# Scores of two head groups issued together, on alternating halves of the array rows

**Profile.** How to read it: one execution, slowest core, us unless ns; L and a number is a source line. 1 busy time by engine, 2 the same in 40 slices (tenths; PEclk the granted TensorE clock), 3 DMA queues, 4 the chain that set the end, 5 groups by cost and what they waited for, 6 DMA issues and landing times.

```text
span 372.1 us, 9450 instructions
## 1 busy us (share of the span) xinstructions
PE 336.7 (90%) x2589; PEld 251.8 (68%) x2589; DVE 311.3 (84%) x1367; ACT 230.9 (62%) x685; POOL 140.4 (38%) x254
## 2 busy tenths in 40 slices
PE   5897999999698999999999999999999999999961
PEld 4834555556467777777877778776777777777851
DVE  2697787887788999899899999999999899999740
ACT  2333321214456787877778787787877778786841
POOL 0020211203641434547264463734447364463222
PEclk9999999999859999999999999999999999999986
DMA  6914000000000000000000000000000000000000
GB/s 175 244 46 116 0 0 0 0 0 3 0 1 2 2 9 3 8 0 7 0 7 7 0 7 0 7 7 0 7 0 7 0 7 7 0 7 0 9 7 7
DMA packets 12657, 6.59 MB, mean 18 GB/s; under 512 B 3508, under 2 KB 12236, under 8 KB 12644
## 3 DMA queue, kind: packets, MB, share of 16 engines
q1 hardware_dynamic: 12644, 6.43, 6.6%
HBM read 5.36 MB, written 1.06 MB: 17 GB/s over the span
## 4 chain that ended last, share of the span: by engine, by line
DVE 40%; PE 38%; issue 14%; ACT 3%; DMA 2%; DVEq 2%; POOL 1%; SPq 1%; POOLq 0%; ACTq 0%
PE bk L432 11%; DVE ssb L1081 8%; PE bq L481 5%; DVE k L1150 4%; PE bk L443 3%; DVE ss L1143 3%; PE bq L363 3%; DVE qh L1181 3%; PE bk L341 3%; DVE pTl L1109 3%; DVE nm L1093 3%; PE bk L344 2%; PE bk L456 2%; DMA rows<-in_p_rows 2%; DVE gs L966 1%
## 5 line engine op out<-in xcount | busy, mean ns | idle before, releaser
L1352 POOL TENSOR_TENSOR biasm<-bias,maskb 128x512 f32<-128x512 f32 x64 | 80.1, 1270 | 7.8 <-DVE mx L1081 7.6
L718 ACT ACTIVATE pr<-ssb,nm 128x128 f32<-128x128 f32 x256 | 81.4, 393 | 0.0
L432 PEld LDWEIGHTS bk<-kT,qT 64*128 64x128 f32 x512 | 63.4, 194 | 19.5 <-DVE mx L1081 9.9
L432 PE MATMUL bk<-kT,qT 64*128 64x128 f32 x512 | 75.5, 292 | 0.5 <-ACT kT L772 0.4
L1081 DVE CUSTOM_DVE_ANT_0 ssb<-bk,biasm 128x128 f32<-128x128 f32 x256 | 59.0, 286 | 9.6 <-issue 6.0
L1109 DVE TENSOR_TENSOR pTl<-bk,pTh 128x512 f16<-128x512 f32 x64 | 43.8, 684 | 0.9 <-ACT pTh L725 0.7
L725 ACT ACTIVATE pTh<-bk 128x512 f16<-128x512 f32 x64 | 38.0, 593 | 8.6 <-PE bk L443 8.6
L443 PE MATMUL bk<-const,pr 128*128 128x128 f32 x256 | 40.3, 280 | 0.3 <-ACT pr L718 0.3
L443 PEld LDWEIGHTS bk<-const,pr 128*128 128x128 f32 x256 | 28.4, 141 | 13.0 <-issue 5.3
L672 ACT ACTIVATE gs<-bk 128x512 f32<-128x512 f32 x20 | 11.9, 595 | 37.6 <-PE bk L341 36.6
L467 PE MATMUL bq<-wq,xnb 128*128 128x512 f32 x64 | 35.2, 636 | 0.0
(11 more groups left out here) (220 smaller groups left out, 703.8 us busy)
## 6 DMA issues: line engine op xcount, KB each, us to landing
xa<-in_x SPq DMA_DIRECT2D x4, 256.0 KB, 4.9
biasr<-relbias_scratch SPq DMA_DIRECT2D x4, 256.0 KB, 4.2
out<-ores SPq DMA_DIRECT2D x16, 64.0 KB, 1.6
wq<-in_L_cond_Wq SPq DMA_DIRECT2D x1, 512.0 KB, 3.9
wo<-in_L_cond_Wout SPq DMA_DIRECT2D x1, 512.0 KB, 4.8
rows<-in_p_rows SPq DMA_DIRECT2D x1, 304.0 KB, 6.5
wg<-in_L_cond_w_gate SPq DMA_DIRECT2D x1, 256.0 KB
wu<-in_L_cond_w_up SPq DMA_DIRECT2D x1, 256.0 KB
```

The source lines that it names most:

```text
L432: last = mm(SB[g % 2][:, i * T:(i + 1) * T], qT[half, HG * (g // 2) + i, :], kT[half, :], start=True, stop=True)
L718: last = fn(pr[:, g % 2, i, :], ssb[:, g % 2, i, :], ACT.Exp, bias=nm[:, HG * g + i:HG * g + i + 1])
L1352: g_.tensor_tensor(biasm[:, hs, :], bias[:, hs, :], maskb[:, bass.ds(m, 1), :].to_broadcast([128, HG, T]), ALU.add).then_inc(g_bias, 1)
```

**Old kernel.**

- timed runs, median (lowest to highest): 374.28 us (373.16 to 375.97)
- profiled execution, span from first to last instruction: 372.1 us
- TensorE matmul busy: 336.7 us, 90%
- TensorE weight load busy: 251.8 us, 68%
- VectorE busy: 311.3 us, 84%
- ScalarE busy: 230.9 us, 62%
- GpSimd busy: 140.4 us, 38%
- score matmuls (L432), 512 instructions: 75.5 us busy, mean 292 ns
- their weight loads, 512 instructions: 63.4 us busy, mean 194 ns
- mean granted TensorE clock: 0.973 of full speed

**Computes.**

```python
q = (xn @ Wq).reshape(b, n, HEADS, DIM_HEAD).transpose(0, 2, 1, 3)
kv = xn @ Wkv
...
q = l2norm(q) * q_scale
k = l2norm(k) * k_scale
sim = jnp.einsum('bhid,bjd->bhij', q, k) * SCALE
...
sim = sim + attn_bias                # a causal and a key mask follow
...
attn = jax.nn.softmax(sim, axis=-1)
out = jnp.einsum('bhij,bjd->bhid', attn, v)
out = out.transpose(0, 2, 1, 3).reshape(b, n, HEADS * DIM_HEAD)
return ln(out @ Wout, g_out)
```

**Modification.**

`scores` takes a half instead of a group, and issues two groups in turn, head by head, lower rows into bank 0 and upper rows into bank 1. It waits until VectorE has read both banks. A step calls it twice instead of four times. The other engines are as they were.

```diff
@@ -417,21 +417,25 @@
 
             SB, PTB, OB, MB, XB = (bk[0], bk[1]), bk[2], bk[3], bk[4], bk[5]
 
-            def scores(m, g):
-                if not live(m):
-                    return
-
-                if g < 2:
+            def scores(m, half):
+
+
+                if not live(m):
+                    return
+
+                if half == 0:
                     pe.wait_ge(c_kT, m + 1)
                 else:
                     pe.wait_ge(c_qT, 2 * m + 2)
-                if later(m) or g >= 2:
-                    pe.wait_ge(e_s, 4 * m + g - 1)
-                half = slice(D * (g % 2), D * (g % 2) + D)
+                if later(m) or half == 1:
+                    pe.wait_ge(e_s, 4 * m + 2 * half)
                 for i in range(HG):
-                    last = mm(SB[g % 2][:, i * T:(i + 1) * T], qT[half, HG * (g // 2) + i, :], kT[half, :],
-                              start=True, stop=True)
-                last.then_inc(t_s, 1)
+                    for r in range(2):
+                        rows_r = slice(D * r, D * r + D)
+                        last = mm(SB[r][:, i * T:(i + 1) * T], qT[rows_r, HG * half + i, :], kT[rows_r, :],
+                                  start=True, stop=True)
+                        if i == HG - 1:
+                            last.then_inc(t_s, 1)
 
             def probs_T(m, g):
                 if not live(m):
@@ -537,7 +541,6 @@
                 probs_T(n, 0)
                 values(p, 3)
                 queries(x, 1)
-                scores(n, 3)
                 keys_values(x)
                 outputs_T(p, 1)
                 null_weights_T(p)
@@ -553,10 +556,9 @@
                 values(n, 1)
                 scores(x, 0)
                 queries_T(x, 1)
-                scores(x, 1)
                 values(n, 2)
                 probs_T(n, 3)
-                scores(x, 2)
+                scores(x, 1)
 
             def normalised_T(g, bank):
                 pe.wait_ge(m_xn, g + 2)
@@ -596,7 +598,6 @@
 
             normalised_T(NG - 1, XB)
             scores(0, 1)
-            scores(0, 2)
             step(0)
             pe.wait_ge(one["v_nvw"], 1)
             step(1)
```

**Estimate beforehand.** In a batch of 16.0 us TensorE and VectorE were taken to hand the critical path to each other. 1.12 + 0.25 - 0.64 = 0.73 us a batch, times 15, made it 11 us slower: 385 us, range 371 to 397.

**Outcome.** Slower: a run takes 3.1% more time than it did.

The changed kernel takes 387.23 us (385.36 to 393.18), the kernel before 375.12 us (373.16 to 377.27) beside it. The ratio is 1.031, with a 95% interval of 1.026 to 1.035; the execution of 393.18 us was a slow one, with a granted clock of 0.937, and is left out of the ratio. The profiled execution has a span of 385.2 us.

The account below looks back on a forecast made before the run.

Parts of the forecast that it names:

- 1.12 us for the bank: Group 2, issued at 201.25 us, must as half of a pair also await bank 1, read until 202.37: 1.12 us later.
- a pair longer than one group: A pair of score groups on TensorE was taken as 1.4 us against 1.16 for one group: 0.25 us more.
- 0.64 us gained by the first pair: The first pair shortens what stands before VectorE's row sums; at most their wait of 0.64 us a batch is gained.
- The middle of the step: The group no longer issued mid-step saves TensorE 1.16 us where VectorE has no wait to lose; no credit in the sum.
- The way to the other side: TensorE catches up before VectorE's row sums, only 0.64 us a batch gained remains: 364 us; faster by over 1%, chance 0.21.

Follow-up runs that it names:

- the second pair alone: Kernel before, with groups 2 and 3 issued as an alternating pair that waits for both banks, groups 0 and 1 in their old places: 397.44 us, ratio 1.064.
- the wait alone: Kernel before, with group 2 made to wait until VectorE has read both banks, no pairs and no alternation: 401.35 us, ratio 1.071.
- the first pair alone: Kernel before, with groups 0 and 1 issued as an alternating pair, groups 2 and 3 as and where they were: 371.76 us, ratio 0.992.

**Why the prediction was right.**

The forecast was 385 us, slower, between 371 and 397 us; the kernel took 387.23 us against 375.12 us.

**The main cause is the second pair's wait for both banks.** Group 2 used to wait only for bank 0, which VectorE had read 1.04 us before TensorE came to it (at 200.21 us, against 201.25), so that it cost no idle time. As half of a pair it also needs bank 1, and TensorE, which works through its list in order, stands idle for 1.36 us ahead of it in a batch. The output transposes, the next queries, the probability transposes and the values behind it start late, and VectorE meets that at the row sums of group 3, where it had no time to spare. In the kernel before, with nothing changed but that wait, TensorE was idle for 1.19 us at the same place, a batch grew from 16.02 to 17.30 us and the kernel took 401.35 us, ratio 1.071 (1.064 to 1.078). In the changed kernel, with the output transposes moved into the idle stretch and both pairs and both waits kept, a batch fell from 16.56 to 16.16 us and the time to 378.96 us.

**The sum had the right parts, with sizes that were off.** The forecast was 1.12 us for the bank, 0.25 us for a pair longer than one group, less 0.64 us gained by the first pair: 0.73 us a batch. The wait for the bank alone delayed group 2 by 1.26 us (4.96 against 3.70 us after the batch's first scores): 1.12 us until VectorE is through with bank 1, and 0.14 us from there to TensorE's start (215.68 to 215.82 us), which the forecast left out. The pair was not longer at all, 1.16 us for eight heads as for four. The first pair let VectorE start on group 1 0.72 us sooner. That is 1.26 - 0.72 = 0.54 us, which is by how much later group 2 was issued in the changed kernel, and the growth of a batch at full clock (16.02 to 16.56 us). The forecast took the first pair's gain from the wait that VectorE loses, as 10.2 us over 16 batches, 0.64 us each. But 16 is the number of waits in a window of 230 us, some 14 batches; the wait in a batch is 0.68 us. It did vanish at the row sums of group 2, but a wait of 0.52 us appeared at those of group 3. What makes the gain count is that the second pair's wait ends 0.72 us sooner: with the second pair alone a batch took 17.29 us, with both pairs 16.56.

**The total agrees better than its parts.** Fifteen batches at 0.54 us are 8.1 us, and 12.1 us were measured. The two profiled executions are 13.1 us apart, 1.7 us of it before the first scores, 10.9 us from there to the first scores of the last batch, and 0.6 us behind. The changed kernel had its clock at half from 27.2 to 34.0 us, in code that the change does not touch, where the kernel before had 1.00; and the batch from 203.67 us took 18.17 us, 1.6 us more than its neighbours, with the clock at 0.53 in the window from 208 to 210 us, just after TensorE had been idle. At about the same mean clock the difference is smaller: three runs of the kernel before with 0.955 took 377.5 to 377.8 us, one of the changed kernel with 0.956 took 387.02 us. The forecast did not speak of the clock. Its 0.73 us, times 15, came to 11 us, so a term sized too high stood in for one that was left out, and that the total fits so well is luck. Whether the idle stretch brings these half clock stretches about stays open: the kernel with the second pair alone had an idle stretch of 1.19 us in each batch and, after the first, no batch with a fallen clock; the one with the wait alone had the same idle stretch and four such batches.

**The alternation worked.** With the two groups of each pair issued one after the other, in the same places and with the same waits, eight heads took 1.71 us instead of 1.16, a batch took 17.20 us instead of 16.56, and the kernel took 400.98 us in its single run. So the change holds a real gain on TensorE, and the wait takes more than it gives. In the Trainium skill, the page "TensorE: Matmul & The Clock Gate", section "Part 3: Packing small matmuls — row/col tiling", says that where a matmul fills only part of the array, several can run at the same time on different tiles of it. The trace agrees, with sixteen score matmuls in the 1.16 us of eight.

**The middle of the step was rightly called worthless.** The forecast gave no credit for the group that is no longer issued in the middle of the step, 1.16 us of TensorE's time. With the second pair alone, which takes it out, a batch is 17.29 us; with the wait alone, which leaves it in, 17.30 us.

**The way to the other side was mispriced.** The forecast said that if only the first pair's gain were left, the kernel would end at 364 us, by 0.64 us in each batch. With the first pair alone it took 371.76 us, ratio 0.992 (0.988 to 0.996), and a batch 15.86 us. The step that failed is to count a wait that VectorE loses as time that the batch gains. VectorE started 0.72 us sooner on group 1 and came to a tiny instruction, the one that works on that group's row maxima (128x4 elements, called the maxima here), and met there a GpSimd instruction of 1.28 us over 128x512 elements, the mask addition, which held it until its own end: 1.21 us for the maxima instead of 0.47. With the first pair alone and GpSimd's instruction cut to 128x4 elements the maxima took 0.15 us. Even so a batch fell only to 15.81 us and the time to 370.07 us, since TensorE's wait for ScalarE's copy of the queries (0.61 us) and the next GpSimd instruction came to bind in its place. In the Trainium skill, the page "SBUF — State Buffer", section "Summary: rules for kernel authors", says that where VectorE has two SBUF inputs while GpSimd reads SBUF, the second to issue blocks until the first is done. The trace agrees: the maxima have both inputs in SBUF, and in the kernel before GpSimd's instruction starts at 202.16 us, the maxima at 202.98 us, and they end at 203.43 and 203.45 us. In the changed kernel the same maxima take 1.15 us, which costs nothing there: VectorE still waits 0.52 us for TensorE at the row sums behind them.

**What to carry to other kernels.**

Work that is issued as one must wait for the later of the two things its parts waited for, and on an engine that works in order, all that stands behind waits too. Before joining two pieces, note when each could start and what comes behind them, and put work that is ready into the gap (here that took 0.40 of the 0.54 us back). When an engine's wait is taken away, look at its next instructions: a small one with a long duration (128x4 elements in 0.47 us, or 1.21, beside others of 0.17) is waiting inside its busy time, and may swallow the gain.

**What was not expected of the hardware.**

- Four heads on the lower array rows and then four on the upper took 1.71 us, only 0.55 us more than four heads alone (1.16 us). Heads in turn took 1.16 us for all eight. At half clock they took 3.06 us, four heads alone 2.04 us, and eight in turn 2.08 us. Why the two groups overlap in part when they are issued one after the other was not tried.
- VectorE's wait for GpSimd is not shown as idle time. It is in the duration of the instruction: from the kernel before to the changed one the maxima's mean rose from 442 ns to 593 ns over the whole run, and VectorE's busy time from 311.3 to 321.1 us with the same instructions.
- TensorE's granted clock was at half after an idle stretch of 1.35 us in one batch of the changed kernel and stayed full in others that look the same (0.53 from 208 to 210 us; 1.00 from 190 to 192 us).
